# The end of an eight-core attention kernel: last shift spread one weighing earlier, one low half moved to VectorE, bf16 turns of the maxima, four gate splits moved

## The chip, the cores and the metric

The kernel runs on all eight cores of one Trainium2 chip, one program on every core, each with 128 of the 1024 tokens and with the whole context and all weights. The metric is the device time of the slowest core in microseconds (us), median of the runs. TensorE has a granted clock with two levels here, 1.2 and 2.4 GHz; in the views 1.00 is the upper one.

## What is computed

Two layers over x (1024 x 128) with a context of 6404 keys (6404 x 128): a linear cross mixing and a routed feed-forward, then attention with 16 heads of 64 and a second routed feed-forward with one shared and eight routed experts. What matters here:

```python
x = x + _L1_xattn_ref(_layernorm(x), ctx, ctx, ...)
    # scores = einsum('bhqd,bhkd->bhqk', Q, K) / sqrt(64); attn = softmax(scores); context = attn @ V; out = context @ Wo.T
x = x + _L1_ffn_ref(_layernorm(x), ...)
    # geglu(x, w1, w2, w3) = gelu(x @ w1) * (x @ w2) @ w3
    # final = sum over e of where(idx == e, geglu(x, W1[e], W2[e], W3[e]), 0); out = shared + final
```

## The kernel before

**Blocks.** build() runs constants_block, layer0_block, attention_block and layer1_experts_block one after the other. Each is a block in which every engine has its own list of instructions, with semaphores between the engines; all engines meet at the end of a block.

**Attention.** Keys are taken in 51 tiles of 128, four tiles to a step, 13 steps (STEPS) to a group; a group (GROUPS, 8) is a pair of heads (ROWS = 256 columns). So there are 104 steps (TOTAL). Precision is kept by splitting: every operand has a high and a low half of 16 bits, and a product is three matmuls. One loop on every engine runs over the step t, with lags. At t TensorE makes the scores of step t (12 matmuls of 256 columns, L588 to L592) and weighs step t-19 (24 matmuls of some 128 columns, L613 to L615, into pv). ScalarE copies the scores of step t from PSUM into a ring in SBUF (L707) and takes the exponential of step t-17 (L717). VectorE keeps the running maximum (L865) and subtracts the shift from step t-16 (subtract_shift, L907). GpSimd makes the low half of the exponentials of step t-17 (rest, L823). The weighing of a step waits for its exponential and its low half.

**The shift of a group.** When a group's scores have ended, last_maximum folds the running maximum to 256 columns (folded_max, L886); one step later TensorE turns it with two transposes against the float32 identity (turn_maxima, L624, TURN_AT = 1), VectorE makes a shift per row (make_shift, L891 to L897), ScalarE a diagonal matrix (L724), and TensorE spreads that over all partitions with one matmul (spread_shift, L629, SPREAD_AT = 3). subtract_shift of the group's first step waits for it (shift_full). While there are scores to make (t < 104) these stand between scores and weighing; afterwards, so for the last group alone, behind the weighing of the same t.

**The tail.** From t = 104 on there are no scores. Steps are numbered from 0; the last group's are 91 to 103. Four of them (LATE_RESTS: 93, 96, 99, 102) have their low half made by VectorE (rest_late, L912): ScalarE writes their exponential twice, first in float32 into a free score bank in PSUM (L716), and VectorE subtracts the high half from that. rest_late of step s stands in VectorE's list behind subtract_shift of step s+2. invert (L919) takes the reciprocal of the sums of a group that has been weighed, and waits for the last weighing of it (pv_done).

**The experts.** At the end of the last scores SyncE loads the gate and down weights into the space of the context (experts.load). In layer1_experts_block GpSimd splits the gate weights of nine experts (SplitWeights.rest, L976), VectorE and TensorE make the norm (L120, L138, L127 to L130), and TensorE goes through the experts; gate matmuls of expert e wait for its split. VectorE picks the expert of each token (one_hot_first_max, L144 to L148) between the products of expert 0 and expert 1 (L1084). keep_warm (L99) is filler for TensorE.

## Time and profile before

| | us |
|---|---|
| median of 3 runs (lowest, highest) | 391.93 (391.52, 392.47) |
| the profiled execution, whole | 391.24 |
| its span, slowest core (7) | 389.4 |
| spans of the eight cores | 383.5 to 389.4 |
| TensorE, VectorE, ScalarE, GpSimd busy | 355.4, 305.0, 262.6, 237.1 |

Busy time is an average over stages that have different limits, and matmuls overlap, so TensorE's 91% says little about its reserve. In the rows further down a line is: start in us from the start of the span, duration in us, engine, line of the kernel, operation, tile written<-tiles read, shape, count, and in brackets the idle time of the engine before it with what ended it. PE is TensorE, PEld its weight load, DVE VectorE, ACT ScalarE, POOL GpSimd. Rows are of core 7 where no other core is named.

### The profile page before, as it was taken

What the parts mean: (1) busy time and instruction counts of PE and PEld (TensorE: products, weight loads), DVE (VectorE), ACT (ScalarE), POOL (GpSimd) and SP (SyncE); (2) the same over time, 40 slices, a digit from 0 to 9 for tenths busy, and PEclk for the clock granted to TensorE, in tenths of its full rate; (3) what the DMA queues carried; (4) which work ended last, traced back from release to release, by engine and by line L of the source; (5) the groups of instructions that cost most, each with busy time, mean ns of one, the idle gap of its engine ahead of it and who ended that gap; (6) DMA issues with size and microseconds to landing.
All of it is one profiled execution on the core that took longest, in us unless ns stands there. A gap on an engine that the chain in (4) does not pass through costs nothing. (4 is left out here: it accounts for less than half of the span.)

```text
span 389.4 us, 10429 instructions; the slowest of 8 cores (383.5 to 389.4 us)
## 1 busy us (share of the span) xinstructions
PE 355.4 (91%) x4462; PEld 328.7 (84%) x4462; DVE 305.0 (78%) x418; ACT 262.6 (67%) x351; POOL 237.1 (61%) x151
## 2 busy tenths in 40 slices
PE   0469999987999999999999999999999996798997
PEld 0459887766999999999999999999999995797897
DVE  4473447789899989988998899799889979694553
ACT  3336667767777867777787787777768876596221
POOL 2740099004766767877778788667767767775710
PEclk9977999999999999999999999999999999899999
DMA  7999700600000000000000000000000007500000
GB/s 174 271 325 319 279 5 0 244 0 3 2 2 2 2 3 2 2 2 3 2 2 2 2 2 3 2 3 2 3 2 2 0 3 244 243 2 3 3 2 7
DMA packets 6125, 21.09 MB, mean 54 GB/s; under 512 B 1464, under 2 KB 2112, under 8 KB 5696
## 3 DMA queue, kind: packets, MB, share of 16 engines
q1 hardware_dynamic: 6080, 20.43, 16.0%
q8 instruction: 35, 0.57, 0.6%
q14 instruction: 10, 0.08, 0.1%
HBM read 20.36 MB, written 0.07 MB: 52 GB/s over the span
## 5 line engine op out<-in xcount | busy, mean ns | idle before, releaser
L823 POOL TENSOR_TENSOR score_ring<-score_ring 128x1024 f16<-128x1024 f32 (+1 forms) x100 | 185.8, 1864 | 94.3 <-ACT score_ring L717 94.3
L613 PE MATMUL pv<-ctx_h,score_ring 128*128 128x129 f16 x816 | 144.9, 222 | 6.5 <-POOL score_ring L823 6.3
L615 PE MATMUL pv<-ctx_h,score_ring 128*128 128x129 f16 x816 | 145.0, 221 | 0.0
L614 PE MATMUL pv<-ctx_l,score_ring 128*128 128x128 f16 x816 | 144.9, 220 | 0.0
L907 DVE TENSOR_TENSOR score_ring<-score_ring,side 128x1024 f32<-128x1024 f32 (+1 forms) x104 | 123.1, 1191 | 3.8 <-PE side L629 3.8
L707 ACT ACTIVATE score_ring<-scores 128x1024 f32<-128x1024 f32 (+1 forms) x91 | 91.7, 1008 | 44.9 <-issue 28.4
L717 ACT ACTIVATE score_ring<-score_ring 128x1024 f32<-128x1024 f32 (+1 forms) x104 | 107.3, 1037 | 20.9 <-DVE score_ring L907 19.8
L588 PE MATMUL scores<-region 128*128 128x256 f16 x408 | 111.2, 273 | 2.4 <-DVE running_max L865 1.5
L865 DVE TENSOR_TENSOR running_max<-scores,running_max 128x1024 f32<-128x1024 f32 x77 | 94.1, 1221 | 22.3 <-ACT score_ring L707 21.5
L592 PE MATMUL scores<-region 128*128 128x256 f16 x408 | 111.2, 273 | 0.0
L589 PE MATMUL scores<-region 128*128 128x256 f16 x408 | 111.2, 273 | 0.0
L613 PEld LDWEIGHTS pv<-ctx_h,score_ring 128*128 128x128 bf16 x816 | 80.1, 98 | 9.5 <-ACT score_ring L717 4.7
L614 PEld LDWEIGHTS pv<-ctx_l,score_ring 128*128 128x128 bf16 x816 | 80.6, 99 | 0.9
L615 PEld LDWEIGHTS pv<-ctx_h,score_ring 128*128 128x128 f16 x816 | 80.1, 98 | 0.0
L588 PEld LDWEIGHTS scores<-region 128*128 128x128 f16 x408 | 40.5, 99 | 7.4 <-DVE running_max L865 2.4
L592 PEld LDWEIGHTS scores<-region 128*128 128x128 f16 x408 | 39.9, 98 | 4.6
L589 PEld LDWEIGHTS scores<-region 128*128 128x128 f16 x408 | 39.9, 98 | 3.5
L311 POOL TENSOR_TENSOR region<-score_ring,region 128x896 f16<-128x896 f32 (+4 forms) x8 | 13.6, 1733 | 8.8 <-ACT region L319 8.8
L854 DVE TENSOR_TENSOR running_max<-scores,running_max 128x512 f32<-128x512 f32 x22 | 15.0, 692 | 4.1 <-ACT score_ring L699 4.1
L699 ACT ACTIVATE score_ring<-scores 128x512 f32<-128x512 f32 (+1 forms) x26 | 15.2, 590 | 3.0 <-PE scores L592 2.2
L1066 ACT ACTIVATE score_ring<-up_ps 128x512 f32<-128x512 f32 x9 | 5.4, 598 | 15.1 <-PE up_ps L1038 15.1
L793 POOL MEMSET bk_pairs<- 128x16 f32 x1 | 0.1, 112 | 24.3 <-POOLq L278 24.3
(180 smaller groups left out, 381.4 us busy)
## 6 DMA issues: line engine op xcount, KB each, us to landing
ctx_raw<-in_up SPq DMA_DIRECT2D x1, 2304.0 KB, 9.9
region<-in_gate SPq DMA_DIRECT2D x1, 2304.0 KB, 10.3
region<-in_down SPq DMA_DIRECT2D x1, 2304.0 KB, 15.0
score_ring<-in_up SPq DMA_DIRECT2D x4, 512.0 KB, 12.0
score_ring<-in_down SPq DMA_DIRECT2D x4, 512.0 KB, 13.1
ctx_raw<-in_ctx_tiles SPq DMA_DIRECT2D x5, 384.0 KB, 17.5
score_ring<-in_ctxT SPq DMA_DIRECT2D x3, 448.0 KB, 7.6
ctx_raw<-in_ctx_tiles SPq DMA_DIRECT2D x3, 448.0 KB, 12.4
```

The costliest lines, as they stand in the source:

```text
L588: nc.tensor.matmul(out, ops.ctxT_h[:, keys], ops.q_h[:, q], start=True, stop=False)
L589: nc.tensor.matmul(out, ops.ctxT_l[:, keys], ops.q_h[:, q], start=False, stop=False)
L592: last = nc.tensor.matmul(out, ops.ctxT_h[:, keys], ops.q_l[:, q], start=False, stop=True)
L613: nc.tensor.matmul(out, high(t)[:, p], ops.ctx_h[:, tile, 0:AUG], start=begin, stop=False, skip_group_check=True)
L614: nc.tensor.matmul(out[:, 0:D], high(t)[:, p], ops.ctx_l[:, tile, :], start=False, stop=False, skip_group_check=True)
L615: last = nc.tensor.matmul(out, low(t)[:, p], ops.ctx_h[:, tile, 0:AUG], start=False, stop=end, skip_group_check=True)
L699: nc.scalar.activation(slot(t)[:, i * BANK:i * BANK + w], bank(u)[:, 0:w], ACT.Copy).then_inc(evacuated, 1)
L707: nc.scalar.activation(slot(t)[:, 0:w], score_ps[t % 2][:, 0:w], ACT.Copy).then_inc(evacuated, units_of(s))
L717: nc.scalar.activation(slot(t)[:, 0:w], slot(t)[:, 0:w], ACT.Exp, scale=EXP_SCALE).then_inc(exp_done, 1)
L823: nc.gpsimd.tensor_tensor(low(t)[:, 0:w], slot(t)[:, 0:w], high(t)[:, 0:w], ALU.subtract).then_inc(rest_done, 1)
L865: nc.vector.tensor_tensor(running, scores, running, ALU.max).then_inc(max_done, units_of(s))
L907: nc.vector.tensor_tensor(by_tile, by_tile, spread(g).unsqueeze(1).to_broadcast([P, n, ROWS]), ALU.subtract).then_inc(shift_done, 1)
```

## The change

Four things are changed, all in the third and fourth block, with one constant made in the second.

- The last group's shift is spread at LAST_SPREAD_AT = 2 in place of 3, so behind the weighing of step 87 in place of step 88.
- A fifth step, 89, has its low half made by VectorE. Its rest_late stands directly behind subtract_shift of step 90 (that of its own iteration, t = 106), so ahead of subtract_shift of step 91. The other four stay where they were (LATE_REST_AT).
- folded_max is bfloat16, and the turn is an ordinary matmul against a bfloat16 identity, ident16, which VectorE copies from ident at the start of layer0_block.
- Four of the nine gate splits stand at the end of GpSimd's list in attention_block, behind a wait for the gate weights; the other five stay in the expert block, behind a wait for ln3.ready (the turned norm).

```diff
-LATE_RESTS = [TOTAL - STEPS + s for s in (2, 5, 8, 11)]
+LATE_RESTS = [TOTAL - STEPS + s for s in (-2, 2, 5, 8, 11)]
+LATE_REST_AT = {TOTAL - STEPS + s: late for s, late in zip((-1, 4, 7, 10, 13), LATE_RESTS)}
+LAST_SPREAD_AT = 2
+EARLY_GATES = 4
...
             link = Chain(dve, dve_chain)
+            nc.vector.tensor_copy(ident16[:], ident[:])
             dve.wait_ge(first.x_loaded, 16)
...
-        folded = sb("folded_max", [P, ROWS])
+        folded = sb("folded_max", [P, ROWS], BF16)
...
-                    last = nc.tensor.transpose(turned_ps(g)[:, j * TOK:(j + 1) * TOK], folded[:, j * TOK:(j + 1) * TOK], ident[:])
+                    last = nc.tensor.matmul(turned_ps(g)[:, j * TOK:(j + 1) * TOK], folded[:, j * TOK:(j + 1) * TOK], ident16[:], start=True, stop=True)
...
-                if 1 <= ended <= GROUPS and since == SPREAD_AT:
+                if 1 <= ended <= GROUPS and since == (LAST_SPREAD_AT if ended == GROUPS else SPREAD_AT):
                     spread_shift(ended - 1)
...
+            pool.wait_ge(experts.gate.loaded, 16)
+            for e in range(EARLY_GATES):
+                experts.gate.rest(nc.gpsimd, e).then_inc(experts.gate_rests, 1)
...
-                if b - 2 in LATE_RESTS:
-                    rest_late(b - 2)
+                if b in LATE_REST_AT:
+                    rest_late(LATE_REST_AT[b])
...
-            for e in range(E1):
-                experts.gate.rest(nc.gpsimd, e).then_inc(gate_rests, 1)
+            pool.wait_ge(ln3.ready, 1)
+            for e in range(EARLY_GATES, E1):
+                experts.gate.rest(nc.gpsimd, e).then_inc(experts.gate_rests, 1)
```

TensorE's list at the end of the last group, before: the turn, then the weighings of steps 87 and 88 (24 rows each, cut here), then the spread, then the weighing of step 89.

```order
L624 MATMUL side<-ident,folded_max 128x128
L613 MATMUL pv<-ctx_h,score_ring 128x129 [waits rest_done,exp_done]
L614 MATMUL pv<-ctx_l,score_ring 128x128
...
L615 MATMUL pv<-ctx_h,score_ring 128x129
L613 MATMUL pv<-ctx_h,score_ring 128x129 [waits rest_done,exp_done]
L614 MATMUL pv<-ctx_l,score_ring 128x128
...
L615 MATMUL pv<-ctx_h,score_ring 128x129
L629 MATMUL side<-diagonal,ones 128x256 [waits diagonal_ready]
L613 MATMUL pv<-ctx_h,score_ring 128x129 [waits rest_done,exp_done]
```

The same place in the changed kernel (its lines are 7 further on, L631 is the turn, L636 the spread).

```order
L631 MATMUL side<-ident,folded_max 128x128
L620 MATMUL pv<-ctx_h,score_ring 128x129 [waits rest_done,exp_done]
L621 MATMUL pv<-ctx_l,score_ring 128x128
...
L622 MATMUL pv<-ctx_h,score_ring 128x129
L636 MATMUL side<-diagonal,ones 128x256 [waits diagonal_ready]
L620 MATMUL pv<-ctx_h,score_ring 128x129 [waits rest_done,exp_done]
L621 MATMUL pv<-ctx_l,score_ring 128x128
...
L622 MATMUL pv<-ctx_h,score_ring 128x129
L620 MATMUL pv<-ctx_h,score_ring 128x129 [waits late_rest,exp_done]
```

The spread now stands between the two weighings, and the weighing of step 89 waits for late_rest in place of rest_done.

VectorE's list there, before: make_shift's last step, subtract_shift of steps 89, 90, 91 (the one that waits for shift_full) and 92, 93, then invert and the next two.

```order
L897 SCALAR_TENSOR_TENSOR row_shift<-side,query_bk 128x2 [waits diagonal_ready,row_chain]
L907 TENSOR_TENSOR score_ring<-score_ring,side 128x1024 [waits evacuated]
L907 TENSOR_TENSOR score_ring<-score_ring,side 128x768 [waits evacuated]
L907 TENSOR_TENSOR score_ring<-score_ring,side 128x1024 [waits shift_full,evacuated]
L907 TENSOR_TENSOR score_ring<-score_ring,side 128x1024 [waits evacuated] x2
L919 RECIPROCAL inverse_sums<-pv 128x2 [waits scaled_ready,pv_done]
L907 TENSOR_TENSOR score_ring<-score_ring,side 128x1024 [waits evacuated] x2
```

And in the changed kernel (L917 is subtract_shift, L922 rest_late, L929 invert).

```order
L907 SCALAR_TENSOR_TENSOR row_shift<-side,query_bk 128x2 [waits diagonal_ready,row_chain]
L917 TENSOR_TENSOR score_ring<-score_ring,side 128x1024 [waits evacuated]
L917 TENSOR_TENSOR score_ring<-score_ring,side 128x768 [waits evacuated]
L922 TENSOR_TENSOR score_ring<-scores,score_ring 128x1024 [waits exp_done]
L917 TENSOR_TENSOR score_ring<-score_ring,side 128x1024 [waits shift_full,evacuated]
L917 TENSOR_TENSOR score_ring<-score_ring,side 128x1024 [waits evacuated] x2
L929 RECIPROCAL inverse_sums<-pv 128x2 [waits scaled_ready,pv_done]
```

One rest_late, waiting for the exponential of step 89, has come in ahead of the subtraction that waits for the shift.

GpSimd's list from the last two groups on, before: low halves, the end of the block, the nine gate splits.

```order
L823 TENSOR_TENSOR score_ring<-score_ring 128x1024 [waits exp_done] x12
L823 TENSOR_TENSOR score_ring<-score_ring 128x768 [waits exp_done]
L823 TENSOR_TENSOR score_ring<-score_ring 128x1024 [waits exp_done] x8
L823 TENSOR_TENSOR score_ring<-score_ring 128x768 [waits exp_done]
L477 UNCONDITIONAL_BRANCH
L1068 UNCONDITIONAL_BRANCH [waits barrier_Pool_Activation_PE_DVE_SP_gather]
L976 TENSOR_TENSOR region<-region 128x512 x9
```

And in the changed kernel (L830 the low halves, L986 the splits).

```order
L830 TENSOR_TENSOR score_ring<-score_ring 128x1024 [waits exp_done] x11
L830 TENSOR_TENSOR score_ring<-score_ring 128x768 [waits exp_done]
L830 TENSOR_TENSOR score_ring<-score_ring 128x1024 [waits exp_done] x8
L830 TENSOR_TENSOR score_ring<-score_ring 128x768 [waits exp_done]
L986 TENSOR_TENSOR region<-region 128x512 [waits gate1_loaded]
L986 TENSOR_TENSOR region<-region 128x512 x3
L484 UNCONDITIONAL_BRANCH
L1078 UNCONDITIONAL_BRANCH [waits barrier_Pool_Activation_PE_DVE_SP_gather]
L986 TENSOR_TENSOR region<-region 128x512 [waits ln3_xT_ready]
L986 TENSOR_TENSOR region<-region 128x512 x4
```

One low half fewer stands in the last but one group, four splits ahead of the block's end, five behind the wait for the norm.

## Rows read from the trace of the kernel before

**Rows 1.** The view of all cores: span, mean granted TensorE clock.

```profile
core 3: 386.7 us, clock 1.000
...
core 7: 389.4 us, clock 0.982
```

**Rows 2.** Busy us by stretch: PE, PEld, DVE, ACT, POOL, granted clock, DMA share, GB/s.

```profile
140.00:180.00 40.00, 40.00 (x537) 37.59 (x536) 35.37 (x39) 30.38 (x35) 30.47 (x18) 1.00 0.01 2
330.80:334.30 3.50, 3.50 (x37) 3.37 (x35) 0.11 (x1) 1.08 (x2) 3.50 (x3) 0.51 0.99 427
```

**Rows 3.** Timeline of TensorE in mid-attention, around one turn: start, us, line, matrices, [idle before].

```profile
186.07 0.38 PE L624 MATMUL side<-ident,folded_max 128*128 128x128 f32 x2
186.29 0.22 PE L613 MATMUL pv<-ctx_h,score_ring 128*128 128x129 f16 x1
```

**Rows 4.** Timeline of TensorE over the end of the last group, weighings and spread.

```profile
329.99 0.22 PE L613 MATMUL pv<-ctx_h,score_ring 128*128 128x129 f16 x1 [1.93 <-POOL score_ring L823]
...
331.84 0.27 PE L613 MATMUL pv<-ctx_h,score_ring 128*128 128x129 f16 x1
...
334.35 0.27 PE L629 MATMUL side<-diagonal,ones 128*128 128x256 bf16 x1
...
336.78 0.22 PE L615 MATMUL pv<-ctx_h,score_ring 128*128 128x129 f16 x1
339.17 0.22 PE L613 MATMUL pv<-ctx_h,score_ring 128*128 128x129 f16 x1 [2.16 <-POOL score_ring L823]
```

**Rows 5.** Timeline of VectorE over the same stretch.

```profile
328.09 0.43 DVE L891 TENSOR_REDUCE side<-side 128x2 f32<-128x256 f32 x1 [0.19 <-PE side L624]
...
334.73 3.48 DVE L907 TENSOR_TENSOR score_ring<-score_ring,side 128x1024 f32<-128x1024 f32 x3 [3.82 <-PE side L629]
338.13 0.16 DVE L919 RECIPROCAL inverse_sums<-pv 128x2 f32<-128x2 f32 x1
...
340.46 1.33 DVE L912 TENSOR_TENSOR score_ring<-scores,score_ring 128x1024 f16<-128x1024 f32 x1
```

**Rows 6.** Timeline of VectorE on core 3 at the same place.

```profile
332.04 3.48 DVE L907 TENSOR_TENSOR score_ring<-score_ring,side 128x1024 f32<-128x1024 f32 x3 [2.67 <-PE side L629]
```

**Rows 7.** Timeline of ScalarE over the same stretch.

```profile
330.08 1.79 ACT L717 ACTIVATE score_ring<-score_ring 128x1024 f32<-128x1024 f32 x2 [0.43 <-DVE score_ring L907]
...
352.38 1.03 ACT L716 ACTIVATE scores<-score_ring 128x1024 f32<-128x1024 f32 x1 [0.95 <-DVE score_ring L907]
```

**Rows 8.** Timeline of VectorE: norm and pick of the expert in layers 0 and 1.

```profile
2.97 0.29 DVE L115 BATCH_NORM_STATS2 ln_stats<-x 128x6 f32<-128x128 f32 x1 [1.72 <-DMA x<-in_x]
...
4.13 0.34 DVE L120 TENSOR_SCALAR region<-x,ln_mv,ln_rstd 128x128 f32<-128x128 f32 x1
...
30.40 0.17 DVE L146 TENSOR_TENSOR value<-hot,rank 128x8 f32<-128x8 f32 x1
...
363.48 0.94 DVE L120 TENSOR_SCALAR ln_xn<-x,ln_mv,ln_rstd 128x128 f32<-128x128 f32 x1
...
365.37 0.28 DVE L130 COPY xT<-turn_ps 128x128 f32<-128x128 f32 x1
...
368.39 0.96 DVE L146 TENSOR_TENSOR value<-gates,rank 128x8 f32<-128x8 f32 x1
...
370.38 0.69 DVE L1084 TENSOR_TENSOR score_ring<-gate_ps,score_ring 128x512 f32<-128x512 f32 x1
```

**Rows 9.** Timeline of TensorE from the start of the expert block.

```profile
362.31 1.72 PE L99 MATMUL router_ps<-ones 128*128 128x128 bf16 x28 [0.30 <-PEq L477]
364.47 0.33 PE L138 MATMUL turn_ps<-ident,ln_xn 128*128 128x128 f32 x1 [0.44 <-DVE ln_xn L120]
...
371.13 0.38 PE L1047 MATMUL down_ps<-region,score_ring 128*128 128x128 f32 x1 [0.40 <-DVE score_ring L1084]
```

**Rows 10.** Timeline of GpSimd, the end of attention and the start of the experts.

```profile
355.20 1.47 POOL L823 TENSOR_TENSOR score_ring<-score_ring 128x768 f16<-128x768 f32 x1 [0.88 <-ACT score_ring L717]
362.30 9.03 POOL L976 TENSOR_TENSOR region<-region 128x512 f16<-128x512 f32 x9 [5.63 <-POOLq L477]
```

More of the change, by code:

```diff
@@ L268, with layer0_block @@
 CTX_HIGH_LATER = range(4, PIECES)
-def layer0_block(nc, x, ident, ones, ones16, rank8, ops, first):
+def layer0_block(nc, x, ident, ident16, ones, ones16, rank8, ops, first):
     ctxT, ctxT_loaded = first.ctxT, first.ctxT_loaded
@@ L470, in load_values, with attention_block @@
             sp.dma_start(tile, self.src[name]).then_inc(self.values_loaded, 16)
-def attention_block(nc, x, ident, ones, ones16, ops, aw, first, experts):
+def attention_block(nc, x, ident, ident16, ones, ones16, ops, aw, first, experts):
     with ExitStack() as ctx:
@@ L986, in __init__ @@
         self.router = ctx.enter_context(nc.sbuf_tensor("wg1", [P, E], FP32))[:]
-        self.loaded = ctx.enter_context(nc.semaphore("experts_loaded"))
+        self.loaded, self.gate_rests = ctx.enter_context(nc.semaphore("experts_loaded")), ctx.enter_context(nc.semaphore("gate1_rests"))
     def load(self, sp):
@@ L1011, in layer1_experts_block @@
         dve_chain, logits_done = sem("e1_dve_chain"), sem("logits1_done")
-        high_ready, low_ready, gate_rests = sem("xT3_high_ready"), sem("xT3_low_ready"), sem("gate1_rests")
+        high_ready, low_ready = sem("xT3_high_ready"), sem("xT3_low_ready")
         up_done, gate_done, gelu_done, hidden_done, down_done, added, stored = (
@@ L1029, in up_and_gate @@
                     if weights is experts.gate:
-                        pe.wait_ge(gate_rests, e + 1)
+                        pe.wait_ge(experts.gate_rests, e + 1)
                     for f in range(FC):
@@ L1113, in build @@
         x, ident, ones, rank8 = sb("x", [P, D]), sb("ident", [P, P]), sb("ones", [P, P]), sb("rank8", [P, E])
-        ones16 = sb("ones16", [P, P], BF16)
+        ones16, ident16 = sb("ones16", [P, P], BF16), sb("ident16", [P, P], BF16)
         ops = Operands(nc, ctx)
@@ L1119, in build @@
         constants_block(nc, ident, ones, ones16, rank8, first.start)
-        layer0_block(nc, x, ident, ones, ones16, rank8, ops, first)
+        layer0_block(nc, x, ident, ident16, ones, ones16, rank8, ops, first)
         experts = Experts(nc, ctx, src, ops, up1)
-        attention_block(nc, x, ident, ones, ones16, ops, aw, first, experts)
+        attention_block(nc, x, ident, ident16, ones, ones16, ops, aw, first, experts)
         layer1_experts_block(nc, x, ident, ones16, rank8, ops, experts, out_d)
```

## The prediction

> **What bounds the kernel now.** I read the view of all cores first. Core 7 is the slowest with 389.4 us, and its mean clock of 0.982 says that TensorE ran part of the time at the lower level; core 3 kept the upper one throughout [rows 1]. Then the busy time by stretch: in mid-attention TensorE is busy 40.00 of 40 us at clock 1.00, and no other engine is above 35.4 [rows 2]. There only work taken off TensorE counts. Then the timelines of the last group, where this is over: TensorE sits idle 1.93 us ahead of the weighing of step 87 and 2.16 us ahead of that of step 91 [rows 4]. The second wait is the one that the change aims at. It follows a chain: TensorE's spread at 334.35 [rows 4], VectorE's subtraction for step 91 at 334.73 after 3.82 us of idleness [rows 5], that step's exponential and low half, the weighing at 339.17. The spread is late because it stands behind the weighing of step 88, which ran from 331.84 to 334.35, 2.5 us in place of 1.4, as the clock in that stretch was 0.51, the lower level of 1.2 GHz, after TensorE had stood idle and then resumed at 329.99 [rows 2, 4]. Last I read the start of the expert block, where the norm, the turn and the pick of the expert stand in a row with GpSimd working beside them [rows 8 to 10].
>
> **Turns in bf16.** One group's two float32 turns occupy TensorE from 186.07 to 186.29, 0.22 us [rows 3]. The filler is a 128 x 128 bf16 matmul as the new turn is: 28 of them take 1.72 us with the last one's 0.22 us of latency, so (1.72 - 0.22)/27 = 0.056 us each [rows 9]. Two cost 0.11. That saves 0.11 us a group, and for groups 1 to 6 (counted from 0) TensorE is the bound when the turn comes: 6 x 0.11 = 0.66 us on the path. For group 0, before weighing starts, VectorE reaches the result later anyway, so I take nothing. For the last group VectorE did wait for the turn [rows 5], and everything behind it up to step 91 starts 0.11 earlier. Bounds: 0 if another engine takes over as the bound in mid-attention, 0.7 if nothing does; VectorE's 35.4 of 40 us leaves it more room than the 0.11 in 35 us that are taken from TensorE, so I take 0.66. The copy that makes ident16 stands ahead of a wait of 1.72 us for x, and a pass over a tile of that shape takes 0.34 [rows 8]: hidden, and 0.3 us if the wait were gone.
>
> **Spread and fifth late half.** The spread now follows the weighing of step 87, so it starts at about 331.84 rather than 334.35, and its result is there at some 332.2, the wait of rows 5 less 2.5. But VectorE's list now has rest_late of step 89 ahead of the subtraction for step 91, and it waits for an exponential. ScalarE could start on step 89 at 330.08, when its subtraction was ready [rows 7]. It now does that step twice, some 1.0 us each, so until 332.1. rest_late of one step takes 1.33 [rows 5], so until 333.4, and 0.1 less for the faster turn: 333.3. The late half, not the spread, sets the new start. Step 91 gains 334.73 - 333.3 = 1.4 us, and of the 2.5 us by which the spread moved 1.1 are given back. GpSimd drops one low half of the four that it made there; that frees 1.9 us of an engine nobody waits for just then, as TensorE reaches step 89 at 334.4 in either case.
>
> What is late next: invert. It stood at 338.13 behind three subtractions and would now be reached at 338.13 - 1.4 = 336.7, but it needs the weighing of step 90, whose last matmul starts at 336.78 and lasts 0.22, so to 337.00 [rows 4, 5]. TensorE has the same work there as before, the spread only stands elsewhere, so this end stays, and VectorE waits 0.3 us at the invert. Queued behind it are the subtractions for steps 94 on. From there VectorE is what the tail follows: ScalarE waits for it as late as 352.38 [rows 7]. So the tail as a whole gains 338.13 - 337.03 = 1.1 us. Bounds: 0.4 us and 1.5 us. The first is what a core at the upper clock gets: on core 3 VectorE waited only 2.67 us for the spread [rows 6], 3.82 - 2.67 = 1.15 us less than on core 7, while the late half holds the new start back equally on both: of 1.5 us some 0.4 are left. The second is the 1.4 and 0.1 with no stall at the invert. I take 1.1, since the slowest core is one with the slow stretch [rows 1].
>
> **Gate splits.** GpSimd's last low half ends at 355.20 + 1.47 = 356.67. Four splits at 9.03/9 = 1.00 us end at 360.7, ahead of the expert block's start at 362.30 [rows 10]: no cost, 1.6 us of slack, and the slack moves along with the tail. The gate weights load from the end of the scores on; the DMA share of 0.99 up to 334.3 [rows 2] is that load, over 20 us before their first split.
>
> In the expert block the norm's last step takes 0.94 us beside GpSimd and 0.34 us for the same shape without it [rows 8]. Without the splits it ends at 363.83, and the turn can start when the 28 fillers are issued, at 363.9, rather than at 364.47 [rows 9]: 0.57 us. But that is not the path's gain. Next on the path is the product of expert 1 at 370.38, for which TensorE waited 0.40 us at 371.13 [rows 8, 9], and it stands behind the pick of the expert. There the step of L146 takes 0.96 us in place of 0.17 [rows 8], and it ends at 369.35, just behind the end of a split (362.30 + 7 x 1.003 = 369.32): a VectorE instruction with two inputs in SBUF ends only when GpSimd's running instruction does. Five splits now start when the turned norm is ready. VectorE ends it at 365.37 + 0.28 = 365.65 [rows 8], less 0.57 that is 365.1. They start then and end at 366.1, 367.1, 368.1, 369.1 and 370.15. The pick comes at 367.4 and is caught by the third, fourth and fifth. Its three two-input steps end at 368.15, 369.15 and 370.2, so the product starts at 370.2 in place of 370.38: 0.16 us. The bounds are 0 (the splits start a little later) and 0.57 + 0.40 = 0.97 us, with the pick free of GpSimd and TensorE never waiting.
>
> The Trainium skill has a rule for this (GPSIMD Engine Reference, section Specifications): GpSimd shares its SBUF interfaces with VectorE, and there is contention with VectorE instructions that have two inputs in SBUF or use both ports. Read as a shared rate, each such step would take about twice its 0.17 us, the product would start some 0.9 us earlier, and the sum below would be 0.8 us larger. The trace speaks for a hold until the running instruction ends.
>
> **Sum.** 0.66 + 1.1 + 0.16 = 1.9 us. Against the profiled execution, 391.24 us whole with a span of 389.4, that is 389.3. This execution is 0.7 us under the median of the runs, 391.93; from the median it is 390.0, and this is the number I give. The lowest sum of bounds is 0.4 us, for 391.5, the highest 3.1 us, for 388.8.
>
> **Rivals.**
> *The late half eats the spread.* If the slowest core of a run has the upper clock through the last group, the tail gains 0.4 rather than 1.1: 1.2 us in all, 390.7. For: core 3 [rows 6]. Against: the cores with the longest spans had the slow stretch, and such a core stays behind.
> *The pick goes free.* If VectorE slips in between two splits, or shares rather than waits, the expert block gives up to 0.97: 2.7 us in all, 389.2. Against: the 0.96 us that ended with a split [rows 8, 10].
> *It doesn't do what it says.* VectorE or the scores' evacuation takes back the turns' 0.66, and the tail gives 0.4: 391.5, which is no change. For: VectorE is at 35.4 of 40 us on average and higher where a group ends.
> *Slower, by the clock.* Where TensorE ran at 0.51, from 330.8 to 334.3, it lost half of 3.5 us, 1.7 us [rows 2]. Nothing followed but the spread. After the change TensorE waits a little before more of the late weighings, since it is up to 0.3 us ahead of its suppliers. Were the clock to fall twice between 340 and 358, where weighings follow each other closely, that costs 3.4 us less some 0.4 of slack, 3.0 against the gain of 1.9: 393.0. It decides from two such stretches on; one gives 391.3, no change. Against: no core shows a fall there now. The Trainium skill (TensorE: Matmul & The Clock Gate, section HAM oscillation) says that idleness of TensorE in a kernel brings the lower clock again and again. By it the shorter wait ahead of step 91 speaks for the change rather than against it.
>
> **How the numbers follow.** About 0.2%, 0.8 us, is what a measurement can tell from no change, so faster means below 391.15. The forecast, 390.0, has 0.48, with a range of its own from 389.4 to 390.6. The small tail, 390.7, has 0.13; the free pick, 389.2, has 0.12; no effect, 391.5, with one fall of the clock in it, has 0.19; slower, 393.0, has 0.08. Faster: 0.48 + 0.13 + 0.12 = 0.73; same 0.19; slower 0.08. The range takes in both bounds of the sum and leaves out the slower case and the edges of no effect: 388.7 to 391.7.
>
> **What would show it.** In the profile after: from a turn to the next weighing there are 0.11 us in place of 0.22; VectorE's subtraction for step 91 follows rest_late with no wait for the spread, and its idle time now stands in front of rest_late, for ScalarE, some 1.2 us; a short wait of the first invert in the tail for TensorE; the norm's last step at 0.34 us; three steps of the pick that end with a split; the experts' product 1 only 0.2 us earlier relative to the block's start. The forecast is wrong if the slowest core's subtraction for step 91 still waits for the spread, if the pick shows 0.17 us a step, or if TensorE shows idle time in mid-attention.

## The result, and the profile after

| | before | after |
|---|---|---|
| median of 13 runs each (lowest, highest), us | 391.52 (390.93, 393.5) | 390.25 (389.17, 391.24) |
| ratio after/before, 95% interval | | 0.9962 (0.9948 to 0.9975) |
| profiled execution, whole | 391.24 | 389.33 |
| its span, slowest core | 389.4 (core 7) | 387.5 (core 3) |
| TensorE, VectorE, ScalarE, GpSimd busy | 355.4, 305.0, 262.6, 237.1 | 352.6, 307.1, 263.1, 235.3 |

The change makes the kernel 0.38% faster, 1.3 us by the medians and 1.5 us by the ratio (0.0038 x 391.5). The forecast was 1.9 us. In some executions the cores of one die run at a lower clock and take longer; medians below leave these out, and e1, e2, e4 and e5, which have no others, are read by stages on cores 4 to 7, the die that was hardly disturbed, one run against the other.

Where the time went is best read by stages, on every core, from the starts of three kinds of rows: the turns (L624 before, L631 after; the second matmul of each), the inverts (L919, L929) and the norm of the experts. "The fall" is a stretch of some 4 us around the weighings of steps 87 and 88 in which the granted clock of a core is at the lower level.

| stage, us | before | after |
|---|---|---|
| first turn to last turn (groups 0 to 7) | 244.15 to 244.22 | 244.06 to 244.12 |
| last turn to the first invert of the tail, cores whose clock falls at the start of the last group | 10.32 to 10.53 (six cores) | 9.29 to 9.45 (four cores) |
| the same, cores at the upper clock | 9.20 (two cores) | 8.89 to 8.92 (four cores) |
| first to last invert of the tail | 20.30 to 20.37 | 20.30 to 20.40 |
| start of the norm to the end | 27.09 to 27.12 | 26.94 to 26.97 |

The sum is 0.1 + 1.05 + 0.15 = 1.3 us on a core with the fall and 0.1 + 0.3 + 0.15 = 0.55 us on one without. The spans of the two slowest cores shown, 389.4 and 387.5, are 1.9 us apart, but that sets a core with the fall (7) against one without (3): 1.46 us of it is the stage from the last turn to the first invert, 10.35 against 8.89, of which 1.15 us is the fall alone (9.20 on the other cores before).

The view of all cores of the changed kernel. The slowest core, 3, has no fall at the start of the last group; it is last because its first turn comes at 83.4 us, where the eight cores spread from 78.9 to 83.4. Before, too, the slowest core (7) was the one whose first turn came last, at 83.4 of 77.5 to 83.4.

```profile
core 3: 387.5 us, clock 0.991
```

Busy us by stretch on core 3, columns as in [rows 2]. In mid-attention it reads as before: TensorE 40.00 of 40, clock 1.00.

```profile
140.00:180.00 40.00, 40.00 (x537) 37.49 (x536) 35.37 (x39) 30.40 (x35) 30.40 (x18) 1.00 0.01 2
```

VectorE's timeline over the end of the last group, core 3, to be held against [rows 5, 6].

```profile
327.82 0.43 DVE L901 TENSOR_REDUCE side<-side 128x2 f32<-128x256 f32 x1
...
328.57 2.08 DVE L917 TENSOR_TENSOR score_ring<-score_ring,side 128x1024 f32<-128x1024 f32 x2
331.85 1.32 DVE L922 TENSOR_TENSOR score_ring<-scores,score_ring 128x1024 f16<-128x1024 f32 x1 [1.21 <-ACT score_ring L724]
333.07 3.46 DVE L917 TENSOR_TENSOR score_ring<-score_ring,side 128x1024 f32<-128x1024 f32 x3
336.46 0.15 DVE L929 RECIPROCAL inverse_sums<-pv 128x2 f32<-128x2 f32 x1
```

The reduction no longer waits for the turn. The subtraction for step 91 (333.07) follows rest_late with no wait of its own, and the idle time, 1.21 us, stands in front of rest_late, for the exponential. The subtraction starts 333.07 - 327.51 = 5.56 us behind the last turn; before, on core 7, it was 334.73 - 327.67 = 7.06. The same place on core 0, whose clock fell:

```profile
core 0: us, PE busy (x) PEld busy (x) DVE busy (x) ACT busy (x) POOL busy (x), PEclk, DMA share, GB/s
326.00:331.00 5.00, 4.22 (x45) 4.19 (x46) 3.79 (x4) 3.12 (x5) 3.91 (x3) 0.66 1.00 341
```

```profile
328.80 1.32 DVE L922 TENSOR_TENSOR score_ring<-scores,score_ring 128x1024 f16<-128x1024 f32 x1 [1.21 <-ACT score_ring L724]
330.01 3.46 DVE L917 TENSOR_TENSOR score_ring<-score_ring,side 128x1024 f32<-128x1024 f32 x3
333.81 0.17 DVE L929 RECIPROCAL inverse_sums<-pv 128x2 f32<-128x2 f32 x1 [0.34 <-PE pv L622]
333.90 2.33 DVE L917 TENSOR_TENSOR score_ring<-score_ring,side 128x1024 f32<-128x1024 f32 x2
```

Here the invert waits 0.34 us for TensorE's last weighing of the group before, which came late because the weighings of steps 87 and 88 ran at the lower clock. That is the new last wait on these cores, and core 3 does not have it.

In mid-attention the turn and what follows it, core 3 (the counterpart of [rows 3]); the last two rows are the end of the next scores and the next weighing.

```profile
150.66 0.28 PE L631 MATMUL side<-ident,folded_max 128*128 128x128 bf16 x2
...
185.97 0.28 PE L631 MATMUL side<-ident,folded_max 128*128 128x128 bf16 x2
186.08 0.22 PE L620 MATMUL pv<-ctx_h,score_ring 128*128 128x129 f16 x1
...
188.64 0.27 PE L599 MATMUL scores<-region 128*128 128x256 f16 x1
188.90 0.22 PE L620 MATMUL pv<-ctx_h,score_ring 128*128 128x129 f16 x1
```

And in the kernel before, core 7:

```profile
150.75 0.38 PE L624 MATMUL side<-ident,folded_max 128*128 128x128 f32 x2
...
188.85 0.27 PE L592 MATMUL scores<-region 128*128 128x256 f16 x1
189.00 0.22 PE L613 MATMUL pv<-ctx_h,score_ring 128*128 128x129 f16 x1
```

From the turn to the first weighing there are 0.11 us in place of 0.22, as forecast. But to the second weighing there are 188.90 - 185.97 = 2.93 us after and 189.00 - 186.07 = 2.93 us before. Score matmuls start 0.11 us apart, so the weighing could start 0.11 us behind the last of them; it starts 0.15 us behind it before and 0.26 us after. What the turn saves is waited away 2.9 us later. No view of idle time shows this: the last matmul still counts as busy for its 0.27 us while the next one waits. So the distance from turn to turn is unchanged, 185.97 - 150.66 = 35.31 against 186.07 - 150.75 = 35.32. What the weighing waited for is on GpSimd's timeline, after and before:

```profile
186.85 1.90 POOL L830 TENSOR_TENSOR score_ring<-score_ring 128x1024 f16<-128x1024 f32 x1 [0.78 <-ACT score_ring L724]
```

```profile
186.96 1.90 POOL L823 TENSOR_TENSOR score_ring<-score_ring 128x1024 f16<-128x1024 f32 x1 [0.79 <-ACT score_ring L717]
```

This low half ends at 188.75 and 188.86, just ahead of the weighing, and itself waits for the exponential, which waits for VectorE's subtraction, which stands behind last_maximum. In the changed kernel:

```profile
184.13 0.42 DVE L896 TENSOR_TENSOR folded_max<-side,running_max 128x256 bf16<-128x256 f32 x1
184.47 1.21 DVE L917 TENSOR_TENSOR score_ring<-score_ring,side 128x1024 f32<-128x1024 f32 x1
```

```profile
185.72 1.06 ACT L724 ACTIVATE score_ring<-score_ring 128x1024 f32<-128x1024 f32 x1 [1.14 <-DVE score_ring L917]
```

That chain starts ahead of the turn (185.97) and does not get shorter with it.

The expert block, VectorE on core 3 (against [rows 8]; the block's fillers start at 360.59):

```profile
361.75 0.35 DVE L126 TENSOR_SCALAR ln_xn<-x,ln_mv,ln_rstd 128x128 f32<-128x128 f32 x1
...
365.73 0.75 DVE L151 TENSOR_TENSOR gates<-logits,peak 128x8 f32<-128x8 f32 x1
366.51 0.96 DVE L152 TENSOR_TENSOR value<-gates,rank 128x8 f32<-128x8 f32 x1
...
367.70 0.77 DVE L154 TENSOR_TENSOR gates<-value,peak 128x8 f32<-128x8 f32 x1
368.51 0.69 DVE L1095 TENSOR_TENSOR score_ring<-gate_ps,score_ring 128x512 f32<-128x512 f32 x1
```

```profile
354.91 4.04 POOL L986 TENSOR_TENSOR region<-region 128x512 f16<-128x512 f32 x4
363.41 5.04 POOL L986 TENSOR_TENSOR region<-region 128x512 f16<-128x512 f32 x5 [4.47 <-DVE xT L136]
```

The norm's last step takes 0.35 us in place of 0.94. The five splits end at 363.41 + 3, 4 and 5 times 1.008 = 366.43, 367.44 and 368.45; the three steps of the pick with two inputs end at 366.48, 367.47 and 368.47, each just behind a split. Product 1 starts 368.51 - 360.59 = 7.92 us into the block, before it was 370.38 - 362.31 = 8.07. The four splits in attention end at 358.95, 1.6 us ahead of the block.

### The profile page after: what moved, and what is told of

Its sections match the earlier page's. It is cut to its first block and busy times, and to the rows that moved or that the text cites. A ratio compares the mean times of both kernels' runs of the same rounds, so it can differ in the third digit from the quotient of the medians.

```text
span 387.5 us, 10432 instructions; the slowest of 8 cores (383.1 to 387.5 us)
## 1 busy us (share of the span) xinstructions
PE 352.6 (91%) x4462; PEld 325.9 (84%) x4462; DVE 307.1 (79%) x420; ACT 263.1 (68%) x352; POOL 235.3 (61%) x150
## 5 line engine op out<-in xcount | busy, mean ns | idle before, releaser
L830 POOL TENSOR_TENSOR score_ring<-score_ring 128x1024 f16<-128x1024 f32 (+1 forms) x99 | 184.0, 1863 | 94.4 <-ACT score_ring L724 94.4
L620 PE MATMUL pv<-ctx_h,score_ring 128*128 128x129 f16 x816 | 143.5, 220 | 6.4 <-POOL score_ring L830 6.1
L622 PE MATMUL pv<-ctx_h,score_ring 128*128 128x129 f16 x816 | 143.5, 219 | 0.0
L621 PE MATMUL pv<-ctx_l,score_ring 128*128 128x128 f16 x816 | 143.4, 218 | 0.0
L917 DVE TENSOR_TENSOR score_ring<-score_ring,side 128x1024 f32<-128x1024 f32 (+1 forms) x104 | 122.9, 1189 | 0.0
```

The lines of the kernel that those rows point to most:

```text
L620: nc.tensor.matmul(out, high(t)[:, p], ops.ctx_h[:, tile, 0:AUG], start=begin, stop=False, skip_group_check=True)
L621: nc.tensor.matmul(out[:, 0:D], high(t)[:, p], ops.ctx_l[:, tile, :], start=False, stop=False, skip_group_check=True)
L622: last = nc.tensor.matmul(out, low(t)[:, p], ops.ctx_h[:, tile, 0:AUG], start=False, stop=end, skip_group_check=True)
L830: nc.gpsimd.tensor_tensor(low(t)[:, 0:w], slot(t)[:, 0:w], high(t)[:, 0:w], ALU.subtract).then_inc(rest_done, 1)
L917: nc.vector.tensor_tensor(by_tile, by_tile, spread(g).unsqueeze(1).to_broadcast([P, n, ROWS]), ALU.subtract).then_inc(shift_done, 1)
```

## The experiments

Edits are against the changed kernel where not said otherwise. Numbers by stage are those of the table above.

**e1: the bf16 turns alone, in the kernel before.**

```diff
-        folded = sb("folded_max", [P, ROWS])
+        folded = sb("folded_max", [P, ROWS], BF16)
...
-                    last = nc.tensor.transpose(turned_ps(g)[:, j * TOK:(j + 1) * TOK], folded[:, j * TOK:(j + 1) * TOK], ident[:])
+                    last = nc.tensor.matmul(turned_ps(g)[:, j * TOK:(j + 1) * TOK], folded[:, j * TOK:(j + 1) * TOK], ident16[:], start=True, stop=True)
```

> The kernel before with the bf16 turns alone (folded maximum, identity and one-pass matmul). The two theories are on mid-attention, from group 0's turn to group 7's, 244.3 us before. The prediction's: TensorE is the bound there, six turns at 0.11 us give 0.66, so 243.7. The one formed from the trace of the changed kernel: the second weighing after a turn starts when GpSimd's low half of that step ends, which hangs on VectorE's work at the group's end and not on TensorE, so five of the six savings are waited away 2.9 us behind the turn; 0.15 to 0.2 us are left, so 244.15. On both, the last group's start of the next subtraction moves by another 0.1. Whole kernel: 0.8 us or 0.3 us faster.

Measured: 246.44 to 246.47 us from first to last turn, against 246.53 to 246.56 on the same cores of e2, which has the float32 turns: 0.1 us, not 0.66. From the last turn to the first invert it is as before, 9.26 and 10.38. The turns alone give what the changed kernel shows in mid-attention.

**e2: the spread one weighing earlier, alone, in the kernel before.**

```diff
-                if 1 <= ended <= GROUPS and since == SPREAD_AT:
+                if 1 <= ended <= GROUPS and since == (2 if ended == GROUPS else SPREAD_AT):
```

> The kernel before with the last shift spread one weighing earlier, alone; GpSimd keeps the low half of step 89. If the fifth late half is needed for the gain (GpSimd would be the next bound), the first invert of the tail stays where it was or gains under 0.3 us. If the gain is the spread's and is cut by the weighing of step 90, for which the invert waits, the time from the last turn to that invert falls from 10.4 to about 9.4 us on cores with the slow stretch and from 9.2 to about 8.7 on the others, as much as in the changed kernel. Whole kernel: 0.5 to 1.0 us faster.

Measured: last turn to first invert 9.23 to 9.24 us on the three cores with the fall and 8.56 on the one without. So the spread alone gives 1.1 us and 0.6 us against the kernel before, as much on the first kind as the whole change does, and more on the second.

**e3: the fifth late half alone, the spread at its old place, in the kernel before.**

```diff
-LATE_RESTS = [TOTAL - STEPS + s for s in (2, 5, 8, 11)]
+LATE_RESTS = [TOTAL - STEPS + s for s in (-2, 2, 5, 8, 11)]
+LATE_REST_AT = {TOTAL - STEPS + s: late for s, late in zip((-1, 4, 7, 10, 13), LATE_RESTS)}
...
-                if b - 2 in LATE_RESTS:
-                    rest_late(b - 2)
+                if b in LATE_REST_AT:
+                    rest_late(LATE_REST_AT[b])
```

> The kernel before with the fifth late half alone, spread at its old place. VectorE makes the low half of step 89 in the time in which it waited for the spread (3.8 us idle on a core with the slow stretch, 2.7 on the others, the late half ends 4.5 us behind the subtraction for step 89): nothing is gained or lost, the time from the last turn to the tail's first invert stays 10.3 us (slow stretch) or 9.2 us. If GpSimd's low half of step 89 held the tail, it falls.

Measured: 10.31 to 10.52 and 9.19 to 9.20, as in the kernel before; 392.73 us in one run, against 392.78 for the kernel before beside it. VectorE's timeline on core 0 shows why it is free there: rest_late fills a wait for the spread that is there in any case.

```profile
333.00 1.32 DVE L914 TENSOR_TENSOR score_ring<-scores,score_ring 128x1024 f16<-128x1024 f32 x1 [1.21 <-ACT score_ring L719]
335.64 3.48 DVE L909 TENSOR_TENSOR score_ring<-score_ring,side 128x1024 f32<-128x1024 f32 x3 [1.31 <-PE side L631]
339.04 0.16 DVE L921 RECIPROCAL inverse_sums<-pv 128x2 f32<-128x2 f32 x1
```

**e4: the changed kernel without the fifth late half.**

```diff
-LATE_RESTS = [TOTAL - STEPS + s for s in (-2, 2, 5, 8, 11)]
+LATE_RESTS = [TOTAL - STEPS + s for s in (2, 5, 8, 11)]
```

> The changed kernel without the fifth late half: GpSimd makes the low half of step 89 again. If the late half pays, this is slower than the changed kernel, by up to the 1.9 us that GpSimd gets back. If it only stands in VectorE's way, as the prediction's sum has it (1.1 of the spread's 2.5 us given back), the subtraction for step 91 starts 0.5 to 1.4 us earlier, the invert then waits for the weighing of step 90, and the whole is equal on cores with the slow stretch and 0.3 us faster on the others.

Measured: 9.29 to 9.30 on the three cores with the fall (9.29 to 9.45 with the late half) and 8.62 on the one without it (8.89 to 8.92). The late half costs little or nothing on the first and 0.3 us on the second. On core 5, one with the fall, the row to look at is the invert:

```profile
335.81 3.48 DVE L917 TENSOR_TENSOR score_ring<-score_ring,side 128x1024 f32<-128x1024 f32 x3 [1.67 <-PE side L636]
340.35 0.17 DVE L929 RECIPROCAL inverse_sums<-pv 128x2 f32<-128x2 f32 x1 [1.06 <-PE pv L622]
```

VectorE starts the subtraction 4.82 us behind the last turn in place of 5.55, 0.7 us earlier, and then waits 1.06 us at the invert in place of 0.34, 0.7 us longer. On these cores the late half sets the start of the subtraction, but the invert sets the time.

**e5: the remaining five splits wait until expert 1's product is done, so until the pick is over.**

```diff
-            pool.wait_ge(ln3.ready, 1)
+            pool.wait_ge(hidden_done, 2)
```

> The changed kernel with the five remaining gate splits behind the product of expert 1 (a wait for two finished products) instead of behind the norm. If each two-input step of the pick is held until GpSimd's running split ends, as predicted, the three steps fall from 0.75, 0.96 and 0.77 us to 0.17 each, TensorE no longer waits for the product, and the expert block from the norm to the end falls by 0.8 us, from 26.95 to 26.15. If those steps are slow for another reason than the splits, nothing changes; if the splits are now too late for expert 4, TensorE waits there and it gets slower.

Measured: norm to end 25.9 us in place of 26.94 to 26.97, 1.0 us gained where 0.8 was expected. The steps of the pick on core 4:

```profile
367.75 0.17 DVE L151 TENSOR_TENSOR gates<-logits,peak 128x8 f32<-128x8 f32 x1
367.95 0.17 DVE L152 TENSOR_TENSOR value<-gates,rank 128x8 f32<-128x8 f32 x1
...
368.35 0.17 DVE L154 TENSOR_TENSOR gates<-value,peak 128x8 f32<-128x8 f32 x1
```

0.17 us each, where the changed kernel has 0.75, 0.96 and 0.77. So the splits cost the pick 2.0 us, of which 1.0 comes through to the end.

**e6: TensorE weighs one step later (lag 20 in place of 19), so that exponential and low half have one step more.**

```diff
-SHIFT_LAG, EXP_LAG, WEIGH_LAG = STEPS + 3, STEPS + 4, STEPS + 6
+SHIFT_LAG, EXP_LAG, WEIGH_LAG = STEPS + 3, STEPS + 4, STEPS + 7
...
-SCALE_AT, TURN_OUT_AT, TAKE_AT, OUT_AT, ADD_AT = 1, 2, 3, 4, 5
+SCALE_AT, TURN_OUT_AT, TAKE_AT, OUT_AT, ADD_AT = 1, 2, 3, 4, 4
```

> The changed kernel with every step weighed one iteration later (lag 20 rather than 19; the output's sum one place earlier to fit). This takes the wait for GpSimd's low half away from behind the turn, at the price of one more iteration of the tail. If the turns' saving is waited away at that low half, the time from one turn to the next in mid-attention (35.24 us in the changed kernel and the one before) falls by at least the 0.11 that a turn saves, to 35.1 or less, and the first and second weighing after a turn start 0.11 and 2.78 us behind it rather than 0.11 and 2.93. If another thing paces the loop, the 35.24 stay.

Measured, 388.28 us in one run, against 392.78 for the kernel before beside it. TensorE on core 2:

```profile
150.59 0.28 PE L631 MATMUL side<-ident,folded_max 128*128 128x128 bf16 x2
...
185.68 0.28 PE L631 MATMUL side<-ident,folded_max 128*128 128x128 bf16 x2
...
188.35 0.27 PE L599 MATMUL scores<-region 128*128 128x256 f16 x1
188.46 0.22 PE L620 MATMUL pv<-ctx_h,score_ring 128*128 128x129 f16 x1
```

The weighing now starts 0.11 us behind the last score matmul: the wait is gone. From turn to turn there are 35.09 us in place of 35.31. One weighing moves from the main loop to the tail, so the stages are compared over both: first turn to last invert takes 271.4 to 271.5 us, where the changed kernel takes 273.3 to 274.0. Between the turns 3.5 us are gained: 0.9 in the first distance (32.1 to 31.2), 0.7 over the next five, 2.0 in the last (35.85 to 33.83); the way from the last turn to the last invert gets 1.0 to 1.7 us longer (30.9). What makes the 0.9 and the 2.0 was not looked at.

**e10: the same lag, spread and fifth late half, but in the kernel before, so with float32 turns and the old splits.** The diff is e6's, e2's and e3's together.

> The kernel before with the early spread, the fifth late half and the weighing one iteration later (lag 20), so with float32 turns and all gate splits in the expert block. In the run with lag 20 and bf16 turns the distance between two turns in mid-attention was 35.09 us. If nothing waits there any more, TensorE is the true bound and a float32 turn costs its full 0.11 us more: 35.20. If another engine's wait still covers it, 35.09 stays.

Measured, 388.81 us in one run, TensorE on core 7:

```profile
150.38 0.38 PE L626 MATMUL side<-ident,folded_max 128*128 128x128 f32 x2
...
185.59 0.38 PE L626 MATMUL side<-ident,folded_max 128*128 128x128 f32 x2
```

35.21 us from turn to turn against 35.09 in e6, and 0.11 more in each of the six distances from group 1 to group 7, 0.66 in all; from first to last turn 241.14 to 241.18 against 240.53 to 240.58. The turns in bf16 are worth 0.6 to 0.7 us as soon as nothing behind them waits. That is the forecast's 0.66, in a kernel in which TensorE really is the bound.

**e9: only the tail's first invert moved, from ahead of the subtraction for step 94 to behind it.**

```diff
-                if w >= STEPS and place(w)[1] == 0:
+                if w >= STEPS and place(w)[1] == 0 and t < TOTAL:
                     invert(place(w)[0] - 1)
...
                     subtract_shift(b)
+                if t > TOTAL and w >= STEPS and place(w)[1] == 0:
+                    invert(place(w)[0] - 1)
```

> The changed kernel with only the first invert of the tail moved from ahead of the subtraction for step 94 to behind it. In the changed kernel the way from the last turn to the last invert is 29.6 us on cores whose clock falls at the start of the last group and 29.3 us on the others. If the stall of VectorE at that invert is what is left of the gain of the earlier spread (1.05 us of the 1.5), the first kind falls to about the others' 29.2 to 29.3, some 0.3 to 0.4 us less, and the others hardly move. If something else follows (GpSimd's low halves, or the fifth late half itself), nothing moves on either.

Measured, 389.79 us in one run beside 394.63 for the kernel before: last turn to last invert 29.2 to 29.3 us on all eight cores, six of them with the fall; in the changed kernel it is 29.6 to 29.8 with the fall and 29.2 to 29.3 without. The fall costs nothing any more. On core 0 (with the fall):

```profile
333.56 4.59 DVE L917 TENSOR_TENSOR score_ring<-score_ring,side 128x1024 f32<-128x1024 f32 x4
338.07 0.16 DVE L929 RECIPROCAL inverse_sums<-pv 128x2 f32<-128x2 f32 x1
```

Four subtractions in a row and no wait. So the stall at the invert was what the cores with the fall had lost.

**e7 and e8: e4's and e5's edits together, and then the invert behind the subtraction for step 95 as well.** e8 adds to e7:

```diff
-                if w >= STEPS and place(w)[1] == 0:
+                if w >= STEPS and place(w)[1] == 0 and t < TOTAL:
                     invert(place(w)[0] - 1)
...
                     subtract_shift(b)
+                if t > TOTAL and w >= STEPS and place(w)[1] == 1:
+                    invert(place(w)[0] - 1)
```

> The changed kernel without the fifth late half and with the remaining splits behind the product of expert 1. If the two act apart, this has both: from the last turn to the invert 9.3 or 8.65 us and from the norm to the end 25.9, so about 1.0 to 1.3 us faster than the changed kernel and 2.3 to 2.8 us than the kernel before. If the late half is needed once other things are faster, less.

> As the run without fifth late half and with late splits, and the tail's first invert moved in VectorE's list behind the subtraction for step 95 (two subtractions later), so that VectorE no longer stands at it waiting for the weighing of step 90. If that stall is what cut the spread's gain, the last weighing ends 0.5 to 1.0 us earlier behind the last turn than in the changed kernel (29.2 us there). If TensorE, or GpSimd with its low halves, is the next bound right there, it gains under 0.3 us.

Measured: e7 389.04 us, ratio to the kernel before 0.9907 (0.9876 to 0.9938); e8 388.23 us, ratio 0.9871 (0.9835 to 0.9906). e7 gains more against the kernel before than the 2.3 to 2.8 us expected, 0.0093 x 392.8 = 3.7, with an interval from 2.4 to 4.9. Last turn to last invert falls from 29.6 and 29.0 us (with and without the fall) to 28.1 to 29.1 and 28.0. Without the late half VectorE is far enough ahead that the invert holds it up at the upper clock too (1.13 us in e7, core 1), and moving the invert gives 1.0 us there.

**e11 and e12: all that helped together, and the same with the fifth late half put back.** e11 is the changed kernel with e6's lag, no fifth late half (e4), the splits behind the pick (e5) and the invert as in e9, which with the new lag stands behind the subtraction for step 95.

> Lag 20, no fifth late half, the remaining splits behind the product of expert 1, the tail's first invert behind the subtraction for step 95, on top of the changed kernel. Against the run with lag 20 alone: 1.0 us from the expert block, and the subtraction for step 91 no longer stands behind the late half, up to 2.4 us earlier; if VectorE is what the tail follows, 2 us or more come of it, if GpSimd's low halves are, under 1. Whole: 2 to 3.4 us under the lag 20 run, 4 to 6 us under the kernel before.

> As the last, with the fifth late half kept on VectorE. If the late half is dead weight on the tail's path, this is slower than that one by 0.5 to 2.4 us between the last turn and the last invert. If it relieves GpSimd where GpSimd sets the pace, it is the faster of the two.

Measured: e11 **385.62 us** (384.83 to 385.66), ratio 0.9825 (0.9789 to 0.9861); e12 386.58 us, ratio 0.9846 (0.98 to 0.9891). Last turn to last invert takes 29.4 us on every core in e11 and 30.9 in e12. The late half costs 1.5 us there. In e6, with the invert at its old place, it is 30.9 too: with the late half kept, moving the invert gives nothing at this lag. Two expectations missed. e11 gains 6.7 us against the 392.35 of the kernel before beside it, where 4 to 6 was said, and the tail gives 1.5 us against e6, between the two cases named (2 or more, under 1). VectorE of e11, core 7:

```profile
326.97 7.73 DVE L917 TENSOR_TENSOR score_ring<-score_ring,side 128x1024 f32<-128x1024 f32 x7
334.74 0.17 DVE L929 RECIPROCAL inverse_sums<-pv 128x2 f32<-128x2 f32 x1
```

and of e12, core 6:

```profile
326.76 2.08 DVE L917 TENSOR_TENSOR score_ring<-score_ring,side 128x1024 f32<-128x1024 f32 x2
330.04 1.34 DVE L922 TENSOR_TENSOR score_ring<-scores,score_ring 128x1024 f16<-128x1024 f32 x1 [1.21 <-ACT score_ring L724]
331.26 5.74 DVE L917 TENSOR_TENSOR score_ring<-score_ring,side 128x1024 f32<-128x1024 f32 x5
```

Seven subtractions without a pause, against two, a wait of 1.21, the late half and five.

## Why the prediction was right, and where it was not

The time, 390.0, is near the measured 390.25, and the sign is right. The nearness is in part luck: the gain was forecast as 1.9 us and measured as 1.3 to 1.5, and the forecast subtracted it from 391.93, the median of three runs, while the thirteen runs beside the changed kernel have 391.52; 391.52 - 1.9 would have been 389.6. The steps did not all hold.

- **The turns failed: 0.66 us forecast, 0.1 measured.** The price of a turn was right (0.22 to 0.11, and 0.66 us over six groups in e6 against e10). The failed step is "for groups 1 to 6 TensorE is the bound when the turn comes", argued from 40.00 busy of 40. The second weighing behind each turn waited already, for 0.04 us, on a chain that does not pass through the turn: last_maximum, subtraction, exponential, low half. With a shorter turn it waits 0.15. Of the distances from turn to turn only one became shorter, that from group 1 to group 2, 35.22 to 35.10 us. "VectorE's 35.4 of 40 leaves it more room" was an average over a loop in which the moment that counts is the end of a group. The lower bound named for this term, another engine taking over, is what happened.
- **The spread: right in mechanism and size on cores with the fall, 1.1 forecast, 1.05 measured.** Start of the subtraction 1.5 us earlier (7.06 to 5.55 behind the turn on cores with the fall) where 1.4 was said, 1.21 us idle ahead of rest_late, a stall at the invert of 0.34 where 0.3 was said. For cores at the upper clock 0.4 was said and 0.3 came.
- **One sentence of it misleads: that the late half gives back 1.1 of the spread's 2.5 us.** For the start of the subtraction it is 0.7 us on such a core (5.55 against 4.82), and for the time little or nothing. e4 starts the subtraction earlier and is no faster on cores with the fall, since the invert waits 1.06. It is the invert that bounds the gain, which e9 shows from the other side.
- **"Such a core stays behind" failed.** The slowest core after the change had no fall. The last group's fall costs a core 0.4 to 0.6 us now (1.1 to 1.3 before), while the cores reach their first turn up to 4.5 us apart. By this the rival with the small tail, 390.7, had more for it than the 0.13 given: the measured 1.3 to 1.5 us lies between it and the forecast.
- **The splits: right.** Hidden in attention with 1.6 us of slack; norm's last step 0.35; turn of the norm 362.16 - 360.59 = 1.57 us into the block in place of 2.16, so 0.59 us earlier where 0.57 was said; the pick held by the third, fourth and fifth split; product 1 0.15 us earlier where 0.16 was said. The Trainium skill (GPSIMD Engine Reference, section Specifications) says that VectorE instructions with two inputs in SBUF contend with GpSimd. The trace agrees that they do, and the size is that of a hold to the end of the running instruction: 0.75 to 0.96 us for steps of 0.17, each ending within 0.05 us of a split's end. Product 1, which has one input in PSUM, takes 0.69 us with splits beside it or without.
- **The rivals.** The pick did not go free by itself, but e5 frees it and gains 1.0 us more, so 1.2 us against the kernel before (27.1 to 25.9), somewhat above the 0.97 named as its bound. "It does nothing" had its first half right: the turns were taken back. The fall of the clock later in the tail did not come in the changed kernel: in the profiled execution no core was at the lower level between 334 and 386 us. It does come in this family, though. In e3 cores 2 and 5 fell again from about 338 and 340 us on, and first to last invert took 21.15 us on them in place of 20.3; in e1 cores 6 and 7 fell again at 344 us. So it is a risk that the profiled execution of the changed kernel did not meet, and not one that the traces exclude.
- **The sign that was to show it wrong was too blunt.** "If TensorE shows idle time in mid-attention": it shows none, and the term was wrong all the same. That the weighing starts 0.11 behind the turn was read as proof of the saving, and the next weighing was not among the signs.

## What to carry to other kernels

On an engine whose instructions overlap, busy 40.00 of 40 does not show that it is the bound; compare the distance between starts with the smallest distance that the same instructions have elsewhere, and follow the saving to the next instruction that has a semaphore. Where an engine issues in order, ask of each wait that is shortened which instruction behind it waits next, and whether that one (here a reciprocal of 0.16 us) can stand one place later. Keep tiny two-input VectorE steps that stand on the path away from a row of long GpSimd instructions.

## What was not expected of the hardware

The fall of the clock at the start of the last group came on six of the eight cores before and four after, with core 3 among neither, and on six in e9, in profiled executions with the same work there; which cores it takes changed from one to the next. With the weighing one iteration later it was rarer: no core of eight in e10, two in e6, one in e11, two in e12, against four to seven at the old lag (before, after, e3, e7, e8, e9). TensorE stands idle for some 2 us there at either lag (2.05 us ahead of step 87's weighing in the changed kernel, 1.76 us ahead of the spread in e6); why it falls less often was not looked into.

On the chip of e1, e2, e4 and e5 cores 4 to 7 needed 246.4 to 246.6 us from first to last turn in place of 244.1 to 244.2, for the same kernels' work. The traces show where: all of it lies in the first two distances, where these cores were granted 0.82 of the clock for some 15 us, a value between the two levels, in e2 on core 4 and, for comparison, in the kernel before on core 7:

```profile
103.00:119.00 16.00, 16.00 (x188) 14.73 (x187) 13.70 (x15) 10.06 (x11) 10.47 (x6) 0.82 0.01 2
```

```profile
103.00:119.00 16.00, 16.00 (x221) 15.22 (x219) 14.95 (x20) 12.00 (x13) 11.34 (x7) 1.00 0.00 1
```

TensorE made 188 matmuls there in place of 221 and counts as busy all the time in both. From group 2 on the distances are the same on both chips, 35.31, 35.24, 35.24, 35.24 and 35.85.
